# A recommendation tower on one Trainium2 core: the second layer turned round, and the last layer moved from TensorE to VectorE

## The chip, the cores and the metric

The kernel runs on 1 core of a Trainium2 chip. The metric is the device time of one execution in microseconds (us). Before the change, three executions gave 216.30, 216.43 and 393.03 us; the median is 216.43 us.

## The reference: what is computed

For 2048 samples, 39 ids each look up a row of 64 numbers in one of 39 tables. The rest is float32 arithmetic:

```python
s = sum(x, axis=-1)                       # 39 sums for each sample
z = s[:, ROW] * s[:, COL]                 # 741 products of pairs
h = concatenate([z, dense_ctx], axis=1)   # 757 columns
h = maximum(h @ W_top1 + b_top1, 0)       # 512
h = maximum(h @ W_top2 + b_top2, 0)       # 256
y = h @ W_top3                            # 1 number for each sample
```

The output is y, 2048 numbers. This case is about the last two lines.

## The kernel before

The samples are taken in 8 chunks of 256 (`CHUNK`), each of 2 tiles of 128 (`TPC`). Each engine has its own program, written out in order by hand, and the engines hand over by semaphores. An engine never passes a wait in its own program, so the order in which `step(c)` calls its parts on an engine decides what stands behind what.

- **Front.** SyncE (SP) loads small tables, sums their rows on VectorE (DVE), loads the weights of the layers, and later loads four tables of 12500 rows in sixteen pieces (`medium`). GpSimd (POOL) gathers the rows of the other tables by indirect DMAs. The order of the loads on SP's queue: the small tables, w1 and w2, the selection matrices, then four small transfers counted by `ld_small_w` (dense columns, ones, b2, w3), then the pieces of the medium tables. Pieces 6 and later wait until VectorE has made the low parts of all weights (`weights_rest(3)`, line 606, in step 0), since they overwrite the staging space.
- **Before the loop on VectorE.** `medium_low()` (lines 580 to 584), the wait for `ld_small_w`, then step 0, which begins with one `sum_piece` (line 693) and `weights_rest(0)` (line 596).
- **A step.** TensorE (PE) transposes the sums of chunk c (line 818) and selects row factors (825) and column factors (837); VectorE multiplies them (`products`, 662 to 666); ScalarE (ACT) rounds the products to the high part `z_hi` (425 to 429), VectorE forms the low part `z_lo` (672 to 678). The first layer (850) is three matmuls for each block: high by high, low by high, high by low, 24 matmuls for each third of the contraction. ScalarE makes `h1_hi` (435) and VectorE `h1_lo` (686).
- **Second layer** (`layer2`, 870). It is run one step late: `layer2(c-1)` stands in step c between the first and the second selection of columns. Its output has the 256 hidden units on partitions, in two halves, and the 256 samples along the row: 4 blocks of the contraction by 2 halves by 3 matmuls of 256 columns, 24 in all.
- **ScalarE's part of it** (`hidden2`, 441). Two activations add b2, which lies along the partitions, clip at zero and write `h2_s`. In ScalarE's order they stand between `round_products(c, 0)` and `round_products(c, 1)`, and in step 1 behind 32 row sums (`place(1)`, line 398).
- **Last layer** (`layer3`, 879). Two tiles by two halves, plain float32 matmuls of one column, 4 calls that show as 8 matmuls in the trace. It stands in TensorE's order behind the first third of `layer1(c)`. ScalarE copies the two columns out (`result`, 446).
- **Look-ups.** Between these parts TensorE looks up the small and medium tables of chunk c+1 (795, 803) and VectorE picks the row in each group of 32 (`pick`, 624 to 638), sums the gathered rows (590) and cuts the sums into three bf16 parts (`cut_step_sums`, 647 to 653) on which the transposition of the next step waits.
- **The bank.** Bank 7 (`B_H2`) is shared by the second layer, the last layer and the broadcast for the medium tables (`medium_hot`, 786 and 392). `y_copied` tells TensorE that it is free again.
- **The end.** After step 7 come `layer2(7)`, `hidden2(7)`, `layer3(7)`, `result(7)` and a store of the last two columns.

The calls that matter stand in this order on VectorE and TensorE:

```python
# VectorE: step(c)
products(c, 2); products_rest(c, 1); place(3); products_rest(c, 2)
# TensorE: step(c)
select_col(c, 0); place(1); layer2(c - 1); place(2); select_col(c, 1)
...
layer1(c, 0); layer3(c - 1); place(5); layer1(c, 1); place(6)
```

Of the kernel before, what the change touches and what calls it, by code (L numbers as in the profile page):

```python
# [9 lines left out]
P = 128  # L10
# [3 lines left out]
H1, H2 = 512, 256  # L14
# [51 lines left out]


# [21 lines left out]
SK = PARTS * NF  # L89
ROUND = 12582912.0  # L90
# [67 lines left out]
def tower(nc, ids_sample, ids_gather, ids_field, group_rows, medium, gathered, dense_t, ones_t, w1, w2, b2, w3,  # L158
# [8 lines left out]
    with ctx:  # L167
        def sb(name, shape, dt):
            return ctx.enter_context(nc.sbuf_tensor(name, shape, dt))

        def sem(name):
            return ctx.enter_context(nc.semaphore(name))
# [55 lines left out]
        w3_s = sb("w3_s", [P, H2 // P], fp32)  # L228
        b2_s = sb("b2_s", [P, H2 // P], fp32)
        h1_hi = sb("h1_hi", [P, H1 // P, CHUNK], fp32r)  # L230
        h1_lo = sb("h1_lo", [P, H1 // P, CHUNK], fp32r)
        h2_s = sb("h2_s", [P, H2 // P, CHUNK], fp32)
# [64 lines left out]
        h2_relu = sem("h2_relu")  # L297
        y_ready = sem("y_ready")
# [4 lines left out]
        M1, M2 = H1 // P, H2 // P  # L303
# [7 lines left out]
        def _(sp):  # L311
# [14 lines left out]
            sp.dma_start(b2_s[:, :], b2).then_inc(ld_small_w, 16)  # L326
# [42 lines left out]
        def _(act):  # L369
# [68 lines left out]
            def hidden2(c):  # L438
                act.wait_ge(h2_ready, c + 1)
                for m in range(M2):  # L440
                    nc.scalar.activation(h2_s[:, m, :], ps[:, B_H2, m * CHUNK:(m + 1) * CHUNK], ACT.Relu,
                                         bias=b2_s[:, m:m + 1]).then_inc(h2_relu, 1)

            def result(c):
                act.wait_ge(y_ready, c + 1)
                nc.scalar.activation(y_s[:, c * TPC:(c + 1) * TPC], ps[:, B_Y, 0:TPC], ACT.Copy).then_inc(y_copied, 1)

# [11 lines left out]
            def step(c):  # L459
                last = c == CHUNKS - 1  # L460

                def place(n):
                    if not last:
                        some_rows(ROWS[c][n])

                parts_by_field(c)
                row_factor(c)
                place(0)
                round_products(c, 0)
                place(1)  # L470
                if c:
                    hidden2(c - 1)
                round_products(c, 1)
                place(2)
                round_products(c, 2)
                if c:
                    result(c - 1)
                place(3)
                for n in fills_of(c + 2):
                    medium_hot(n)  # L480
                hidden1(c)
                if not last:
                    some_rows(ROWS[c][4])
                    rows_through(dense(c + 2) - 1)
# [3 lines left out]
            hidden2(CHUNKS - 1)  # L488
            result(CHUNKS - 1)

        @block.vector
        def _(dve):
# [196 lines left out]

            def sum_piece(m, piece):  # L690
                lo, hi = PIECES[piece]
                dve.wait_ge(ld_med[m * NP + piece], 16)
                nc.vector.tensor_reduce(sums[:, m * MR + lo:m * MR + hi],  # L693
                                        piece_rows(m, piece, lo, hi).rearrange("p (r d) -> p r d", d=DIM),
                                        AX.X, ALU.add).then_inc(med_used, 1)
# [20 lines left out]
            def step(c):  # L716
# [26 lines left out]
                products_rest(c, 1)  # L743
                place(3)
                products_rest(c, 2)
                if last:
                    return
# [13 lines left out]
            dve.wait_ge(ld_small_w, 16 * NSW)  # L761
            for c in range(CHUNKS):
                step(c)
            hidden_rest(CHUNKS - 1)

        @block.tensor
        def _(pe):
# [89 lines left out]
            def layer2(c):  # L857
                if c == 0:
                    pe.wait_ge(w_lo_ready, NZ + 1)
                else:  # L860
                    pe.wait_ge(y_copied, c)

                pe.wait_ge(mhot_ready, sum(f[0] <= c + 2 for f in FILLS))
                for k in range(M1):
                    if k % 2 == 0:
                        pe.wait_ge(h1_lo_ready, c * (M1 // 2) + k // 2 + 1)
                    for m in range(M2):
                        to = slice(m * P, (m + 1) * P)
                        for i, (w, v) in enumerate(((w2_hi, h1_hi), (w2_hi, h1_lo), (w2_lo, h1_hi))):
                            ins = nc.tensor.matmul(ps[:, B_H2, m * CHUNK:(m + 1) * CHUNK], w[:, k, to], v[:, k, :],  # L870
                                                   start=k == 0 and m == 0 and i == 0, stop=k == M1 - 1 and i == 2,
                                                   skip_group_check=True)
                ins.then_inc(h2_ready, 1)

            def layer3(c):
                pe.wait_ge(h2_relu, c * M2 + M2)
                for t in range(TPC):
                    for k in range(M2):
                        ins = nc.tensor.matmul(ps[:, B_Y, t:t + 1], h2_s[:, k, t * P:(t + 1) * P], w3_s[:, k:k + 1],  # L879
                                               start=k == 0, stop=k == M2 - 1)  # L880
                ins.then_inc(y_ready, 1)
# [10 lines left out]
            def step(c):  # L892
# [19 lines left out]
                if c:  # L912
                    layer3(c - 1)
# [10 lines left out]
            layer3(CHUNKS - 1)  # L924
# [90 lines left out]
```

## Time and profile before

| what | value |
|---|---|
| median of three executions | 216.43 us |
| the profiled execution's own time | 216.56 us |
| its span, first to last instruction | 214.8 us |
| share of the span busy: PE, DVE, ACT, POOL | 75%, 76%, 42%, 64% |
| granted TensorE clock, mean over the span | 0.885 |
| DMA moved | 29.20 MB |

The span is 1.8 us shorter than the time of the same execution; what lies outside it is start and end of the program. "Busy" counts compute instructions only. No engine is busy all the time: the limit changes from stage to stage, so the mean shares don't say what an edit is worth. The chain of waits and the timeline of a single stage do.

### The profile page before, as it was taken

To read this page: it belongs to the slowest core of one execution; us is meant where nothing else is said; L and a number is where in the kernel's file an instruction comes from. 1 tells how busy PE (TensorE), PEld (TensorE's weight loads), DVE (VectorE), ACT (ScalarE), POOL (GpSimd) and SP (SyncE) were. 2 spreads that over 40 slices of the span, in tenths; PEclk is the share of its full clock that TensorE was granted. 3 is DMA by queue.
4 is the path that set the end of the run, shared out by engine and by line. 5 is a ranking of instruction groups with operands and counts; after the bars stand their busy time and mean duration, and the time that the engine had idled before them with its cause. 6 is when DMAs were issued, how large, how long until landed. Compare 5 with 4: busy or idle time off the path is not lost.

```text
span 214.8 us, 3862 instructions
## 1 busy us (share of the span) xinstructions
PE 161.5 (75%) x1446; PEld 143.7 (67%) x1446; DVE 162.3 (76%) x333; ACT 90.5 (42%) x329; POOL 138.4 (64%) x144
## 2 busy tenths in 40 slices
PE   0198953071599294897896998899889899987994
PEld 0032143051599193896896897899779799986993
DVE  3989986799999589799978888558768858954320
ACT  2099941511383958793214232431352143134121
POOL 4977777777777777777777777777777777100000
PEclk9997558555569859999999999999999999999998
DMA  5999999991129998111111111111111111000000
GB/s 164 408 425 417 347 363 324 413 384 31 31 40 385 417 419 351 34 29 24 24 35 25 28 24 30 28 24 29 29 27 26 28 31 24 15 0 0 4 0 0
DMA packets 10052, 29.20 MB, mean 136 GB/s; under 512 B 3953, under 2 KB 4209, under 8 KB 8881
## 3 DMA queue, kind: packets, MB, share of 16 engines
q1 hardware_dynamic: 4930, 24.02, 29.1%
q0 software_dynamic: 4480, 4.60, 9.7%
q10 hardware_dynamic: 624, 0.35, 0.6%
q8 instruction: 11, 0.18, 0.3%
q14 instruction: 7, 0.06, 0.1%
HBM read 28.95 MB, written 0.01 MB: 135 GB/s over the span
## 4 chain that ended last, share of the span: by engine, by line
PE 47%; DVE 18%; POOL 11%; DMA 8%; ACT 8%; issue 7%; DVEq 0%
PE ps L850 29%; POOL grows L359 11%; PE ps L870 5%; DVE sums L693 4%; DMA stage<-medium 4%; DVE ps L624 4%; PE ps L795 4%; ACT stage L398 3%; DMA grows<-gathered,ids_g 3%; PE ps L879 3%; DVE ps L662 2%; PE ps L837 2%; PE ps L803 2%; DVE z_lo L672 1%; ACT mhot L392 1%
## 5 line engine op out<-in xcount | busy, mean ns | idle before, releaser
L359 POOL DMA_INDIRECT grows<-gathered,ids_g x140 | 138.2, 987 | 44.8 <-issue 42.4
L850 PE MATMUL ps<-z_hi,w_hi 128*128 128x256 f32 x192 | 57.2, 298 | 0.1
L850 PE MATMUL ps<-z_lo,w_hi 128*128 128x256 f32 x192 | 55.4, 288 | 0.0
L850 PE MATMUL ps<-z_hi,w_lo 128*128 128x256 f32 x192 | 55.2, 288 | 0.0
L850 PEld LDWEIGHTS ps<-z_hi,w_hi 128*128 128x128 f32 x192 | 37.9, 197 | 0.3 <-DVE z_lo L672 0.2
L850 PEld LDWEIGHTS ps<-z_lo,w_hi 128*128 128x128 f32 x192 | 37.9, 197 | 0.0
L850 PEld LDWEIGHTS ps<-z_hi,w_lo 128*128 128x128 f32 x192 | 37.8, 197 | 0.0
L624 DVE COPY_PREDICATED ps<-bits,ps 128x352 f32<-128x352 int32 (+25 forms) x75 | 31.7, 422 | 5.0 <-PE ps L795 2.7
L795 PE MATMUL ps<-blocks,hot 128*128 128x128 bf16 (+2 forms) x384 | 25.9, 233 | 11.2 <-DVE s_raw L636 4.6
L795 PEld LDWEIGHTS ps<-blocks,hot 128*128 128x128 bf16 (+2 forms) x384 | 24.3, 110 | 12.4 <-DVE s_raw L636 5.0
L775 PE MATMUL ps<-quot,onehot_w 96*128 96x512 f16 (+2 forms) x32 | 15.3, 584 | 11.0 <-DVE quot L510 10.0
L686 DVE SCALAR_TENSOR_TENSOR h_lo<-ps,h_hi 128x512 fp32r<-128x512 f32 x16 | 10.8, 689 | 15.7 <-ACT h_hi L435 15.7
L385 ACT ACTIVATE hot<-ps,part_c 128x512 bf16<-128x512 f32 (+2 forms) x32 | 18.5, 747 | 5.6 <-PE ps L775 5.6
L870 PE MATMUL ps<-h_hi,w_hi 128*128 128x256 f32 x64 | 19.6, 307 | 0.7 <-DVE h_lo L686 0.7
L542 DVE TENSOR_REDUCE h_s<-low 128x32 f32<-128x2048 f32 (+2 forms) x8 | 18.3, 2282 | 1.8 <-DMA low<-group_rows 1.8
L870 PE MATMUL ps<-h_hi,w_lo 128*128 128x256 f32 x64 | 18.8, 294 | 0.0
L870 PE MATMUL ps<-h_lo,w_hi 128*128 128x256 f32 x64 | 18.8, 294 | 0.0
L775 PEld LDWEIGHTS ps<-quot,onehot_w 96*128 96x128 f16 (+2 forms) x32 | 4.3, 136 | 21.6 <-issue 11.3
L662 DVE TENSOR_TENSOR ps<-rowv,ps 128x512 f32<-128x512 f32 x16 | 11.0, 692 | 9.4 <-PE ps L837 8.0
L693 DVE TENSOR_REDUCE sums<-low 128x25 f32<-128x1600 f32 (+1 forms) x10 | 17.7, 1800 | 0.0
L425 ACT ACTIVATE z_hi<-ps 128x512 fp32r<-128x512 f32 x16 | 9.5, 597 | 19.4 <-DVE ps L662 19.1
L435 ACT ACTIVATE h_hi<-ps 128x512 fp32r<-128x512 f32 x16 | 9.5, 596 | 19.0 <-PE ps L850 19.0
(75 smaller groups left out, 249.3 us busy)
## 6 DMA issues: line engine op xcount, KB each, us to landing
low<-group_rows SPq DMA_DIRECT2D x7, 1024.0 KB, 10.2
low<-medium SPq DMA_DIRECT2D x8, 800.0 KB, 11.0
low<-medium SPq DMA_DIRECT2D x4, 768.0 KB, 12.4
stage<-medium SPq DMA_DIRECT2D x4, 768.0 KB, 7.6
grows<-gathered,ids_g POOLq DMA_INDIRECT x140, 2.5
stage<-w SPq DMA_DIRECT2D x1, 1536.0 KB, 12.3
low<-group_rows SPq DMA_DIRECT2D x1, 640.0 KB, 9.9
stage<-w SPq DMA_DIRECT2D x1, 512.0 KB, 15.3
```

The costliest lines, as they stand in the source:

```text
L359: nc.gpsimd.indirect_dma_start(out=grows[:, c % SLOTS, t, j, :], out_offset=None, in_=gathered[j], in_offset=bass.IndirectOffsetOnAxis(ap= ...
L385: nc.scalar.activation(hot[0:used, g, b * 512:(b + 1) * 512], ps[0:used, at % HOT_BANKS, :], ACT.Relu, bias=bias_a[0:used, :] if g < NGA e ...
L425: nc.scalar.activation(z_hi[:, 2 * k:2 * k + 2, :], halves(COL_BANK[k]), ACT.Copy).then_inc(z_hi_ready, 1)
L542: nc.vector.tensor_reduce(small_sums[0:used, g * R:(g + 1) * R], rows[0:used, g % RING, :].rearrange("p (r d) -> p r d", d=DIM), AX.X, ALU ...
L624: ins = nc.vector.copy_predicated(x[:, :, :, 0:k], bits[:, at, 0:nb, 4 - level:5 - level].broadcast_to([P, nt, nb, k]), x[:, :, :, k:2 * k])
L662: nc.vector.tensor_tensor(halves(col), rowv[:, :].unsqueeze(1).broadcast_to([P, 2, CHUNK]), halves(col), ALU.mult).then_inc(z_ready, 1)
L686: nc.vector.scalar_tensor_tensor(out=h1_lo[:, both, :], in0=halves(B_H1 + pair), scalar=0.0, in1=h1_hi[:, both, :].bitcast(fp32), op0=ALU.max,
L693: nc.vector.tensor_reduce(sums[:, m * MR + lo:m * MR + hi], piece_rows(m, piece, lo, hi).rearrange("p (r d) -> p r d", d=DIM), AX.X, ALU.a ...
L775: nc.tensor.matmul(ps[0:used, at % HOT_BANKS, :], onehot_w[0:QK, g, 0:used], quot[:, b * 512:(b + 1) * 512], start=True, stop=True).then_i ...
L795: ins = nc.tensor.matmul(x[:, first * R:(first + n) * R], hot[0:used, g, at:at + P], blocks[0:used, a, g, 0:n * R], start=a == 0, stop=a = ...
L850: ins = nc.tensor.matmul(ps[:, B_H1 + m // 2, m % 2 * CHUNK:(m % 2 + 1) * CHUNK], w[0:n, kc, to], v[0:n, kc, :], start=kc == 0 and m % 2 = ...
L870: ins = nc.tensor.matmul(ps[:, B_H2, m * CHUNK:(m + 1) * CHUNK], w[:, k, to], v[:, k, :], start=k == 0 and m == 0 and i == 0, stop=k == M1 ...
```

## The change

The second layer swaps its operands. The samples of a tile become the stationary side, so the output has 128 samples on partitions and the 256 hidden units along the row; again 24 matmuls of 256 columns for a chunk. The bias, which now lies along the row, is put into the bank ahead by one matmul for each tile with 33 rows: ones on the stationary side, and on the moving side the rounded bias in row 0 and its remainder in row 32. VectorE makes these two parts once, in `bias_parts`, between the wait for `ld_small_w` and step 0. The last layer becomes one VectorE instruction for each tile: it clips the bank at zero, multiplies by w3, which is repeated on all partitions, and sums along the row into `y_s`. `hidden2` and ScalarE's `result` are gone, and so is `layer3` on TensorE. VectorE's `result(c-1)` stands behind `products_rest(c, 1)` and ahead of `place(3)` and `products_rest(c, 2)`. The load of w3 grows from 1 KB to 128 KB, that of b2 from 1 KB to 50 KB.

```diff
+RESULT_EARLY = True
+K2 = 33
...
-        w3_s = sb("w3_s", [P, H2 // P], fp32)
-        b2_s = sb("b2_s", [P, H2 // P], fp32)
+        w3_s = sb("w3_s", [P, H2], fp32)
+        b2_raw = sb("b2_raw", [K2, H2 + P], fp32)
+        b2_parts = sb("b2_parts", [K2, H2 + P], fp32r)
...
-            sp.dma_start(b2_s[:, :], b2).then_inc(ld_small_w, 16)
+            sp.dma_start(b2_raw[:, :], b2).then_inc(ld_small_w, 16)
             sp.dma_start(w3_s[:, :], w3).then_inc(ld_small_w, 16)
...
 # ScalarE
-            def hidden2(c):
-                act.wait_ge(h2_ready, c + 1)
-                for m in range(M2):
-                    nc.scalar.activation(h2_s[:, m, :], ps[:, B_H2, m * CHUNK:(m + 1) * CHUNK], ACT.Relu,
-                                         bias=b2_s[:, m:m + 1]).then_inc(h2_relu, 1)
-            def result(c):
-                act.wait_ge(y_ready, c + 1)
-                nc.scalar.activation(y_s[:, c * TPC:(c + 1) * TPC], ps[:, B_Y, 0:TPC], ACT.Copy).then_inc(y_copied, 1)
...
 # VectorE
+            def bias_parts():
+                link(nc.vector.tensor_copy(b2_parts[:, :], b2_raw[:, :]))
+                nc.vector.tensor_tensor(b2_parts[K2 - 1:K2, 0:H2], b2_raw[K2 - 1:K2, 0:H2],
+                                        b2_parts[K2 - 1:K2, 0:H2].bitcast(fp32), ALU.subtract).then_inc(b2_ready, 1)
+            def result(c):
+                dve.wait_ge(h2_ready, c + 1)
+                for t in range(TPC):
+                    ins = nc.vector.scalar_tensor_tensor(
+                        out=h2_s[:, t, :], in0=ps[:, B_H2, t * H2:(t + 1) * H2], scalar=0.0, in1=w3_s[:, :],
+                        op0=ALU.max, op1=ALU.mult, accum_out=y_s[:, c * TPC + t:c * TPC + t + 1])
+                ins.then_inc(y_copied, 1)
...
                 products_rest(c, 1)
+                if c and RESULT_EARLY:
+                    result(c - 1)
                 place(3)
                 products_rest(c, 2)
...
             dve.wait_ge(ld_small_w, 16 * NSW)
+            bias_parts()
             for c in range(CHUNKS):
                 step(c)
             hidden_rest(CHUNKS - 1)
+            result(CHUNKS - 1)
...
 # TensorE, layer2(c)
+                pe.wait_ge(b2_ready, 1)
+                for t in range(TPC):
+                    nc.tensor.matmul(ps[:, B_H2, t * H2:(t + 1) * H2], b2_parts[:, H2:], b2_parts[:, 0:H2],
+                                     start=t == 0, stop=False, skip_group_check=True)
                 for k in range(M1):
                     if k % 2 == 0:
                         pe.wait_ge(h1_lo_ready, c * (M1 // 2) + k // 2 + 1)
-                    for m in range(M2):
-                        to = slice(m * P, (m + 1) * P)
-                        for i, (w, v) in enumerate(((w2_hi, h1_hi), (w2_hi, h1_lo), (w2_lo, h1_hi))):
...
+                    for t in range(TPC):
+                        here = slice(t * P, (t + 1) * P)
+                        for i, (v, w) in enumerate(((h1_hi, w2_hi), (h1_hi, w2_lo), (h1_lo, w2_hi))):
+                            ins = nc.tensor.matmul(ps[:, B_H2, t * H2:(t + 1) * H2], v[:, k, here], w[:, k, :],
+                                                   start=False, stop=k == M1 - 1 and i == 2, skip_group_check=True)
                 ins.then_inc(h2_ready, 1)
-            def layer3(c):
...
                 layer1(c, 0)
-                if c:
-                    layer3(c - 1)
...
             layer2(CHUNKS - 1)
-            layer3(CHUNKS - 1)
```

## Rows read from the trace of the kernel before

**Rows 1.** The page, part 1: busy time, share of the span, instructions.
```profile
PE 161.5 (75%) x1446; PEld 143.7 (67%) x1446; DVE 162.3 (76%) x333; ACT 90.5 (42%) x329; POOL 138.4 (64%) x144
```
**Rows 2.** Busy time by stretch: PE, PEld, DVE, ACT, POOL, granted clock, DMA share, GB/s.
```profile
89.00:104.40 15.40, 12.68 (x120) 11.96 (x121) 14.51 (x22) 10.41 (x54) 11.59 (x13) 1.00 0.14 27
137.30:156.40 19.10, 17.44 (x189) 16.88 (x189) 12.99 (x33) 6.04 (x15) 14.40 (x16) 1.00 0.14 27
```
**Rows 3.** The chain of waits, steps 2 to 7: start us, us, what.
```profile
107.66 0.79 PE ps L879 x8
...
109.91 2.95 PE ps L850 x24
...
114.16 2.89 PE ps L850 x24
...
152.97 2.89 PE ps L850 x24
...
201.00 0.78 PE ps L879 x8
```
**Rows 4.** The chain of waits, its end.
```profile
207.71 3.04 PE ps L870 x24
...
210.77 0.85 ACT h_s L441 x2
...
211.66 1.07 PE ps L879 x8
...
212.75 0.17 ACT y_s L446
```
**Rows 5.** Timeline, 44 to 63 us: start us, us, engine, what, idle before.
```profile
45.00 1.82 DVE L693 TENSOR_REDUCE sums<-low 128x25 f32<-128x1600 f32 x1
47.33 0.38 ACT L420 ACTIVATE rowv<-ps 128x256 f32<-128x256 f32 x1 [2.00 <-PE ps L825]
47.87 0.69 DVE L662 TENSOR_TENSOR ps<-rowv,ps 128x512 f32<-128x512 f32 x1
...
61.65 1.22 DVE L606 TENSOR_TENSOR w_lo<-stage,w_hi 128x1024 fp32r<-128x1024 f32 x1
62.90 0.33 SPq L341 DMA_DIRECT2D stage<-medium  x1
```
**Rows 6.** The chain of waits, 78 to 89 us.
```profile
78.02 9.24 DMA stage<-medium
...
87.28 1.07 ACT stage L398 x8
88.36 0.72 ACT h_s L441 x2
```
**Rows 7.** VectorE's timeline, in steps 1, 2 and 4.
```profile
89.59 0.69 DVE L672 TENSOR_TENSOR z_lo<-ps,z_hi 128x512 fp32r<-128x512 f32 x1 [1.00 <-ACT z_hi L425]
...
107.31 0.41 DVE L666 TENSOR_TENSOR z_last<-rowv,ps 101x256 f32<-101x256 f32 x1
107.64 0.68 DVE L672 TENSOR_TENSOR z_lo<-ps,z_hi 128x512 fp32r<-128x512 f32 x1
...
109.95 2.14 DVE L624 COPY_PREDICATED ps<-bits,ps 128x576 f32<-128x576 int32 x5 [0.71 <-PE ps L795]
...
116.07 0.24 DVE L653 TENSOR_TENSOR s_cut<-s_rest,s_cut 128x78 bf16<-128x78 f32 x1
...
153.60 0.24 DVE L653 TENSOR_TENSOR s_cut<-s_rest,s_cut 128x78 bf16<-128x78 f32 x1
```
**Rows 8.** Groups by line and shape: busy us, mean ns of one, idle before.
```profile
L398 ACT ACTIVATION_READ_ACCUMULATOR stage<-stage 128x1 f32 x48 | 9.1, 189 | 0.0
...
L665 DVE TENSOR_TENSOR ps<-rowv,ps 128x256 f32<-128x256 f32 x8 | 3.4, 424 | 1.8 <-PE ps L837 1.8
...
L510 DVE SCALAR_TENSOR_TENSOR quot<-quot 32x2048 f16<-32x2048 f16 x1 | 2.3, 2283 | 0.0
...
L508 DVE TENSOR_SCALAR quot<-stage,field_c 32x2048 f16<-32x2048 f32 x1 | 1.3, 1275 | 0.0
```

More of the change, by code:

```diff
@@ L227, in tower @@
         w2_lo = sb("w2_lo", [P, H1 // P, H2], fp32r)
-        w3_s = sb("w3_s", [P, H2 // P], fp32)
-        b2_s = sb("b2_s", [P, H2 // P], fp32)
+        w3_s = sb("w3_s", [P, H2], fp32)
+        b2_raw = sb("b2_raw", [K2, H2 + P], fp32)
+        b2_parts = sb("b2_parts", [K2, H2 + P], fp32r)
         h1_hi = sb("h1_hi", [P, H1 // P, CHUNK], fp32r)
         h1_lo = sb("h1_lo", [P, H1 // P, CHUNK], fp32r)
-        h2_s = sb("h2_s", [P, H2 // P, CHUNK], fp32)
+        h2_s = sb("h2_s", [P, 2, CHUNK], fp32)
         small_sums, small_rest = h2_s[:, 0, 0:NG * R], h2_s[:, 1, 0:NG * R]
@@ L296, in tower @@
         h2_ready = sem("h2_ready")
-        h2_relu = sem("h2_relu")
-        y_ready = sem("y_ready")
+        b2_ready = sem("b2_ready")
         y_copied = sem("y_copied")
@@ L302, in tower @@
         QB = BATCH // 512
-        M1, M2 = H1 // P, H2 // P
+        M1 = H1 // P
         NZ = (KC + 1) // 2
@@ L470, in step @@
                 place(1)
-                if c:
-                    hidden2(c - 1)
                 round_products(c, 1)
@@ L475, in step @@
                 round_products(c, 2)
-                if c:
-                    result(c - 1)
                 place(3)
@@ L487, in _ @@
                 step(c)
-            hidden2(CHUNKS - 1)
-            result(CHUNKS - 1)
         @block.vector
@@ L743, in step @@
                 products_rest(c, 1)
+                if c and RESULT_EARLY:
+                    result(c - 1)
                 place(3)
                 products_rest(c, 2)
+                if c and not RESULT_EARLY:
+                    result(c - 1)
                 if last:
@@ L866, in layer2 @@
                         pe.wait_ge(h1_lo_ready, c * (M1 // 2) + k // 2 + 1)
-                    for m in range(M2):
-                        to = slice(m * P, (m + 1) * P)
-                        for i, (w, v) in enumerate(((w2_hi, h1_hi), (w2_hi, h1_lo), (w2_lo, h1_hi))):
-                            ins = nc.tensor.matmul(ps[:, B_H2, m * CHUNK:(m + 1) * CHUNK], w[:, k, to], v[:, k, :],
-                                                   start=k == 0 and m == 0 and i == 0, stop=k == M1 - 1 and i == 2,
-                                                   skip_group_check=True)
-                ins.then_inc(h2_ready, 1)
-            def layer3(c):
[L876 to L881, printed above, removed]
+                    for t in range(TPC):
[3 more added lines that the diff above has]
+                                                   start=False, stop=k == M1 - 1 and i == 2, skip_group_check=True)
+                ins.then_inc(h2_ready, 1)
             pe.wait_ge(blocks_ready, 1)
@@ L911, in step @@
                 layer1(c, 0)
-                if c:
-                    layer3(c - 1)
                 place(5)
@@ L977 @@
     arrays["ones_t"] = np.ones((1, BATCH), f32)
-    arrays["b2"] = np.ascontiguousarray(np.asarray(inputs["b_top2"]).reshape(H2 // P, P).T)
-    arrays["w3"] = np.ascontiguousarray(np.asarray(inputs["W_top3"]).reshape(H2 // P, P).T)
+    arrays["b2"] = np.zeros((K2, H2 + P), f32)
+    arrays["b2"][[0, K2 - 1], :H2] = np.asarray(inputs["b_top2"])
+    arrays["b2"][:, H2:] = 1
+    arrays["w3"] = np.tile(np.asarray(inputs["W_top3"]).reshape(1, H2), (P, 1))
     c_field = np.zeros((NL, 3), f32)
```

## The prediction

> **What bounds the kernel now.** I read the page first. TensorE and VectorE are busy for 75% and 76% of the span [rows 1], so the mean doesn't say which one an edit has to relieve. I then split the span into stretches. In the stretch around step 1's end VectorE is busy for 14.51 of 15.40 us and TensorE for 12.68; in step 4 it is TensorE with 17.44 of 19.10 us, and VectorE has 12.99 [rows 2]. Both stretches show a granted clock of 1.00. Then I followed the chain of waits through each stage, to see whose time it is. Up to 87 us the chain is front work: VectorE in step 0, then a transfer of the medium tables that lands at 87.26 [rows 6]. From there to about 104 us it runs on ScalarE and VectorE. From step 2's middle on it is TensorE's, and the last layer lies on it in each of steps 2 to 7: six times some 0.79 us, of which the first and the last are shown [rows 3]. The end is a relay of four pieces [rows 4]. So an edit that relieves TensorE and loads VectorE pays from 104 us on, and costs before it.
>
> **TensorE, steps 2 to 7.** `layer3` goes: 6 × 0.79 = 4.74 us off the chain [rows 3]. The second layer keeps its count, 24 matmuls of 256 columns with 24 weight loads, so the swap of sides is costed at nothing. Two bias matmuls of 256 columns come in. I price them at 0.12 each, since 24 matmuls of that width take 2.95 us [rows 3], so 0.24 a chunk; they have 33 rows instead of 128, and the bounds are 0.1 below (hidden by the wait for `h1_lo`) and 0.4 above (no overlap with their neighbours). In steps 2 and 3 the second layer runs while VectorE is late, so the cover there is VectorE's picking and adding of pieces. In step 6 most of it is covered the same way; I count 0.1. In steps 4, 5 and 7 it is on the chain: 3 × 0.24 = 0.72. In steps 4 and 5 the pick starts 0.24 later and the look-up behind it, no longer covered by `layer3`, then waits about 0.1: 0.2 together. TensorE's sum: −4.74 + 0.72 + 0.1 + 0.2 = −3.72 us.
>
> **VectorE's new pair.** Each `result` is two instructions that read 128x256 from the bank and sum along the row. The nearest row is the product of the same shape from the same memory, 424 ns [rows 8]; back to back such rows start 0.33 apart (107.31 and 107.64) [rows 7]. The sum along the row is not shown on VectorE. ScalarE's form of it issues a second instruction, of 189 ns by itself [rows 8], though eight of these instructions take 1.07 us together, 0.13 each [rows 6]. So a pair costs from 2 × 0.33 = 0.66 to 2 × (0.42 + 0.19) = 1.22 us; I take 0.9, two starts of 0.33 and two reads of about 0.1. The Trainium skill, page "VectorE: DVE Perf Modes", section "Two Vector instructions with no wait between them", says that an operation which also writes out its accumulator is two instructions; no row here has one on VectorE. Who waits behind the pair: `products_rest(c, 2)`, a pick, and the cuts on which the next transposition waits. Its own wait is already met: the second layer is done before VectorE can have `products(c, 1)`.
>
> - Step 2: after its z_lo part at 107.64 VectorE had 0.15 us of waiting for ScalarE and 0.71 for the look-up [rows 7]. TensorE's look-up now ends 0.79 earlier, so the pick starts some 0.1 us earlier than before and the last cut, which began at 116.07, ends near 116.2. TensorE's last third ended at 117.05, now 116.26 [rows 3]. They meet, so 0.79 is saved, with no room left.
> - Step 4: the last cut ended at 153.84 [rows 7], TensorE's last third at 155.86 [rows 3], 2.0 us later. With 0.55 less on TensorE, 0.9 more on VectorE and 0.3 of VectorE's waiting used up, 0.9 us of room stays. Steps 3, 5 and 6 look alike, with room from 0.4 to 0.9. Nothing.
>
> **The front.** Here VectorE's added work is bare. `rowv` is ready at 47.71 and VectorE starts the first product at 47.87, straight behind other work; it then runs without a pause to `weights_rest(3)` at 61.65, and the medium pieces are issued 0.03 after that ends, at 62.90 [rows 5]. So `bias_parts`, which goes in just ahead of 45.00, delays the whole stream and its landing. It is a copy of 384 elements a row and a subtraction of 256, one after the other. Copy: 2048 elements took 1.28 us in a one-source instruction [rows 8], which gives 0.24 for 384; at the two-source rate of 424 ns for 256 it would be 0.6. Subtraction: 0.33 to 0.42. With the link between them, 0.6 to 1.05; I take 0.75, as the copy has one source, and zero as the low end should the stream have slack that I don't see. The larger loads, some 180 KB on SP's queue, land well before VectorE waits for them, and I cost them at nothing; at most they delay the first gathers by 0.4.
>
> **Step 1.** ScalarE works at the chain: the rows of the last piece, then `hidden2` with 0.72 us, then the high part [rows 6]. Without `hidden2`, VectorE's z_lo, which waited 1.00 us, starts at 88.87 instead of 89.59 [rows 7]. Then the pair of 0.9 comes in ahead of the last third. VectorE was never idle again until step 2's look-up, so 0.9 − 0.72, less a few hundredths of hand-over, gives +0.13 us.
>
> **The end.** Now: two activations 0.85, last layer 1.07, copy 0.17, with the hand-overs 2.15 us after the second layer [rows 4]. After: the pair, 0.9, with one hand-over. The bias matmuls add 0.24, of which 0.1 disappears in a wait for the second `h1_lo` (3.04 for 24 matmuls against 2.89) [rows 3, 4]. So −1.25 + 0.15 = −1.1 us.
>
> **The sum.** −3.72 + 0.75 + 0.13 − 1.1 = −3.94 us, against the profiled execution's 216.56: 212.6. That execution lies 0.13 above the median, so I say 212.5, 1.8% below 216.43.
>
> **Rivals.**
>
> 1. *The pair is dearer.* For: no row shows VectorE's accumulating form, and step 2 has no room. Against: 424 ns for the plain one. With a pair of 1.4 instead of 0.9, step 1, step 2 and the end each pay 0.5, the others stay in their room: 214.1 us. The Trainium skill, page "Vector Engine (DVE) Microarchitecture Reference", section "Points that are easy to get wrong", says that this form with two non-bf16 sources in SBUF halves its throughput, as nothing is left for the accumulator. Here one source is in PSUM; and a form with two f16 sources in SBUF, though without a sum, took 2283 ns for 2048 elements, 1.1 ns each [rows 8], which isn't halved. By the rule's rate, were it to hold here too, the pair would be about 1.4.
> 2. *The front is cheaper than thought.* If the stream of pieces hides `bias_parts` and the pair is 0.7, it is 212.5 − 0.75 − 3 × 0.2: 211.2 us. For it: many transfers queue behind one another between 63 and 87 us, and the last is issued at 78.02, long before it lands [rows 6]. Against: their start hangs on VectorE.
> 3. *TensorE's time is taken by new waits.* In steps 2 to 7 the freed 0.79 is followed by a wait for a pick, a z_lo or a cut that was hidden under `layer3`. If nearly all steps do so, the end's 1.1 and the front's costs are what stays: about 216 us. Against: room of 0.9 in step 4; for: two of six steps have none.
> 4. *Slower: VectorE becomes the bound in every step.* The price decides. Step 1, step 2 and the end pay the whole excess x over 0.9, four steps pay x − 0.8. The gain of 3.9 is gone at x = 1.0, a pair of 1.9; 2% slower needs 8.3 us, x = 1.65, a pair of 2.55, so 1.3 us for each instruction: 221 us. That is three times the plain row of its shape [rows 8], and I see no reason for it.
>
> **Chances.** My forecast 0.55, rival 1 0.17, rival 2 0.14, rival 3 0.10, rival 4 0.04. The forecast's own range is 211.6 to 213.5, from the bounds of the pair (three times −0.24 or +0.32), of `bias_parts` (−0.15 or +0.3) and the bias matmuls, not all at one end. For 8 in 10 it takes in rivals 1 and 2: 210.9 to 214.9. What this measurement can tell from no change is 2%, a time under 212.1 or over 220.8. About a third of my forecast and all of rival 2 lie under 212.1: faster 0.35, slower 0.04, within 2% 0.61.
>
> **What would show it.** In the profile after: no rows of `layer3`; a pair on VectorE in each step, its starts 0.45 apart; the first product 0.75 later than 47.87 and the first piece issued near 63.6; the last piece landing near 88.0; the steps from 4 on shorter by 0.45 to 0.8; under 1 us from the last matmul to the last VectorE instruction. I am wrong if VectorE's cuts end after TensorE's last third in steps 3 to 6, if the pair is over 1.2, or if the 24 matmuls of the second layer take more than 2.9 us with the samples as weights.

## The result, and the profile after

| | before | after |
|---|---|---|
| median of 7 executions | 217.41 us | 214.51 us |
| lowest and highest | 216.30 to 393.03 | 213.56 to 215.40 |
| the profiled execution's own time | 216.56 | 214.51 |
| its span | 214.8 | 212.7 |

The ratio is 0.9891 with a 95% interval from 0.9858 to 0.9924: the change makes the kernel 1.1% faster, by 2.4 us, and the interval lies clear of 1, though the change is smaller than 2%. The ratio compares executions in the fast state alone, so the one of 393.03 us is left out, and the median of the other six is 216.94. The forecast was 1.8%, a ratio of 0.982, which lies outside the interval. The time lies above the forecast's own range, 211.6 to 213.5, and within the wide one, 210.9 to 214.9, near its upper end. About half of the gain that the sum promised isn't there: between the two profiled executions it is 2.05 us, where the sum said 3.94.

The page, part 1, of the kernel after (busy time, share of the span, instructions):

```profile
PE 160.1 (75%) x1398; PEld 139.9 (66%) x1398; DVE 167.9 (79%) x367; ACT 83.2 (39%) x305; POOL 138.0 (65%) x144
```

Against [rows 1] VectorE has 5.6 us more, ScalarE 7.3 less, and TensorE, which lost eight matmuls a chunk and got two, only 1.4 less. That is the first sign: the last layer's 0.79 us a chunk should have shown as more. To see where the time went, I cut the execution at a point that comes once in each step, the start of ScalarE's `s_parts` activation, which follows the transposition. A step's length is the distance from one to the next; the last row runs to the end of the execution, measured by its own time.

| stretch | before | after | change | the sum said |
|---|---|---|---|---|
| start to step 3 | 117.56 | 117.76 | +0.20 | +0.09 |
| step 3 | 19.75 | 18.88 | −0.87 | −0.79 |
| steps 4 and 5 | 38.13 | 38.40 | +0.27 | −0.90 |
| step 6 | 16.90 | 16.43 | −0.47 | −0.69 |
| step 7 and the end | 24.22 | 23.04 | −1.18 | −1.65 |

Steps 4 and 5 became longer, not shorter. These are the two starts between which step 4 lies, in the timeline of ScalarE, first before, then after:

```profile
137.31 0.38 ACT L413 ACTIVATE s_parts<-ps 117x256 bf16<-117x256 f32 x1
...
156.38 0.38 ACT L413 ACTIVATE s_parts<-ps 117x256 bf16<-117x256 f32 x1
```

```profile
136.64 0.38 ACT L419 ACTIVATE s_parts<-ps 117x256 bf16<-117x256 f32 x1
...
155.85 0.38 ACT L419 ACTIVATE s_parts<-ps 117x256 bf16<-117x256 f32 x1
```

The chain of waits of the kernel after shows what lies in that step (start, us, what; lines 877 and 885 are the bias matmuls and the second layer, 614 the pick, 813 the look-up of the medium tables):

```profile
137.58 0.43 PE ps L877 x2
138.00 3.06 PE ps L885 x24
...
143.04 0.91 DVE ps L614
...
146.21 0.69 PE ps L813 x12
```

The two bias matmuls take 0.43 us of the chain, and the second layer 3.06, where 24 matmuls of this width take 2.89 to 2.95 in [rows 3] and the second layer itself took 2.82 in step 4 before. VectorE's pick, which before stood beside TensorE's work, is now a piece of the chain. TensorE's timeline at this place gives the detail (start, us, instruction, idle before):

```profile
137.07 0.28 PE L835 MATMUL ps<-s_parts,select_w 117*128 117x256 bf16 x1 [0.85 <-ACT s_parts L419]
137.19 0.38 PE L847 MATMUL ps<-s_parts,select_w 117*128 117x256 bf16 x2
137.50 0.50 PE L877 MATMUL ps<-b_parts 33*128 33x256 f32 x2
137.93 0.38 PE L885 MATMUL ps<-w_hi,h_hi 128*128 128x256 f32 x1
138.16 0.28 PE L885 MATMUL ps<-w_lo,h_hi 128*128 128x256 f32 x1
```

From 138.16 on a matmul starts every 0.12 us. Before it, from the first selection of columns at 137.19 to the pair, to the second layer's first matmul and to its second, the starts are 0.31, 0.43 (for two) and 0.23 apart.

The front and the end, in VectorE's timeline and in the chain:

```profile
44.96 0.50 DVE L682 CAST b_parts<-b_raw 33x384 fp32r<-33x384 f32 x1
45.49 0.41 DVE L683 TENSOR_TENSOR b_parts<-b_raw,b_parts 1x256 fp32r<-1x256 f32 x1
45.94 1.82 DVE L697 TENSOR_REDUCE sums<-low 128x25 f32<-128x1600 f32 x1
...
48.81 0.69 DVE L652 TENSOR_TENSOR ps<-rowv,ps 128x512 f32<-128x512 f32 x1
```

```profile
206.54 0.43 PE ps L877 x2
206.97 3.08 PE ps L885 x24
...
210.07 0.42 DVE h_s L689
...
210.50 0.34 DVE h_s L689 x2
```

The bias parts push the first piece from 45.00 to 45.94 and the first product from 47.87 to 48.81 [rows 5], the whole 0.94. At the end one pair replaces the relay of [rows 4]. The pair in VectorE's timeline in step 1, and then in the groups by line and shape (busy us, mean ns, idle before):

```profile
90.08 0.41 DVE L689 SCALAR_TENSOR_TENSOR h_s<-ps,w_s 128x256 f32<-128x256 f32 x1
90.42 0.08 DVE L689 DVE_READ_ACCUMULATOR h_s<-ps,w_s 128x1 f32 x1
90.42 0.42 DVE L689 SCALAR_TENSOR_TENSOR h_s<-ps,w_s 128x256 f32<-128x256 f32 x1
...
90.76 0.42 DVE L666 TENSOR_TENSOR z_lo<-ps,z_hi 128x256 fp32r<-128x256 f32 x1
```

```profile
L689 DVE SCALAR_TENSOR_TENSOR h_s<-ps,w_s 128x256 f32<-128x256 f32 x16 | 6.1, 416 | 2.2 <-PE ps L885 2.2
...
L689 DVE DVE_READ_ACCUMULATOR h_s<-ps,w_s 128x1 f32 x16 | 1.3, 82 | 0.0
```

### The profile page after: what moved, and what is told of

It reads as the page before. It is cut to its first block, busy times and chain, and to the rows that moved or that the text cites. A ratio compares the mean times of both kernels' runs of the same rounds, so it can differ in the third digit from the quotient of the medians.

```text
span 212.7 us, 3776 instructions
## 1 busy us (share of the span) xinstructions
PE 160.1 (75%) x1398; PEld 139.9 (66%) x1398; DVE 167.9 (79%) x367; ACT 83.2 (39%) x305; POOL 138.0 (65%) x144
## 4 chain that ended last, share of the span: by engine, by line
PE 43%; DVE 18%; DMA 11%; POOL 11%; ACT 8%; issue 7%; SPq 0%; DVEq 0%
PE ps L860 22%; POOL grows L365 11%; PE ps L885 9%; DMA stage<-medium 7%; DVE ps L614 5%; PE ps L805 5%; ACT stage L404 3%; DMA grows<-gathered,ids_g 3%; DVE sums L697 3%; PE ps L813 2%; PE ps L847 2%; DVE ps L652 2%; ACT low L404 1%; ACT mhot L398 1%; PE ps L796 1%
## 5 line engine op out<-in xcount | busy, mean ns | idle before, releaser
L860 PE MATMUL ps<-z_hi,w_hi 128*128 128x256 f32 x192 | 56.4, 294 | 0.9 <-DVE z_lo L662 0.9
L860 PE MATMUL ps<-z_lo,w_hi 128*128 128x256 f32 x192 | 54.8, 285 | 0.0
L860 PEld LDWEIGHTS ps<-z_hi,w_hi 128*128 128x128 f32 x192 | 37.4, 195 | 1.1 <-DVE z_lo L662 1.1
L860 PEld LDWEIGHTS ps<-z_lo,w_hi 128*128 128x128 f32 x192 | 37.4, 195 | 0.0
L860 PEld LDWEIGHTS ps<-z_hi,w_lo 128*128 128x128 f32 x192 | 37.3, 194 | 0.0
L885 PE MATMUL ps<-w_hi,h_hi 128*128 128x256 f32 x64 | 20.7, 324 | 0.9 <-DVE h_lo L676 0.9
L885 PE MATMUL ps<-w_lo,h_hi 128*128 128x256 f32 x64 | 19.7, 308 | 0.0
L885 PE MATMUL ps<-w_hi,h_lo 128*128 128x256 f32 x64 | 19.5, 305 | 0.0
```

The lines of the kernel that those rows point to most:

```text
L860: ins = nc.tensor.matmul(ps[:, B_H1 + m // 2, m % 2 * CHUNK:(m % 2 + 1) * CHUNK], w[0:n, kc, to], v[0:n, kc, :], start=kc == 0 and m % 2 = ...
L885: ins = nc.tensor.matmul(ps[:, B_H2, t * H2:(t + 1) * H2], v[:, k, here], w[:, k, :], start=False, stop=k == M1 - 1 and i == 2, skip_group ...
```

## The experiments

The theory after reading the two traces (A) is that the bias matmuls, priced 0.24 a chunk, cost some 0.66, because they have 33 rows between neighbours of 117 and 128; and where a look-up stands behind a pick, part of the freed 0.79 turns into a wait. The rivals are that the price is right (B), that the swap of sides is what costs (C), that VectorE bounds more steps than thought, and that the front costs more. Times are medians, ratios are to the kernel before in the same job, with 95% intervals. What settles most of them is the length of step 4, taken as in the table above: 19.07 us before, 19.21 after. In kernels with the same pair it repeats to 0.02 us, while the times of the kernel after lie up to 1.8 us apart.

**e1, without the bias matmuls.** b2 is left out of the output.

```diff
 # TensorE, layer2(c)
-                for t in range(TPC):
-                    nc.tensor.matmul(ps[:, B_H2, t * H2:(t + 1) * H2], b2_parts[:, H2:], b2_parts[:, 0:H2],
-                                     start=t == 0, stop=False, skip_group_check=True)
...
-                                                   start=False, stop=k == M1 - 1 and i == 2, skip_group_check=True)
+                                                   start=k == 0 and t == 0 and i == 0, stop=k == M1 - 1 and i == 2, ...)
```

> The changed kernel without its two bias matmuls in each chunk; the second layer's first matmul clears the bank instead. It leaves b2 out of the output. Theory A (the bias matmuls are the term that was too small: in the changed kernel 0.43 us for themselves, 0.17 ahead of them and some 0.05 behind, 0.66 a chunk, and 0.27 for the wait for the pick that they bring in steps 4 and 5): steps 4, 5 and 7 are shorter by 0.7 to 0.9 each and the end by 0.4, together 2.5 to 3 us, 211.8 where the changed kernel has 214.5. Theory B (as in the prediction, 0.24 a chunk): 1.0 us, 213.5. Theory C (the swap of sides is what costs): the second layer from its first matmul to the next selection of columns stays over 3.1 us and the time over 214.

Measured: 212.36 us, ratio 0.9809 (0.9784 to 0.9833), against 0.9891 of the kernel after. Step 4 is 18.60 long, step 5 18.57, 0.61 and 0.62 less than after, step 6 0.41 less, step 7 and the end 0.96 less. So it is the bias matmuls: 2.6 us by these stretches and some 2.1 by the medians, between A's 2.5 to 3 and B's 1.0. (This execution reached step 3 0.33 us later than the one of the kernel after.) From the first selection of columns to the second matmul of the second layer (137.53 to 137.87) there is 0.34 us, as in the kernel before, where that is 137.86 to 138.20. The swap of sides costs at most 0.05 us in a step (18.60 here, 18.55 in e5 below, with the old sides); C falls. The wait for the pick, which A had put down to the bias matmuls, is still there without them: the chain goes through VectorE's pick in steps 4 and 5 here too.

**e4, the same matmuls over 128 rows.** The added rows are zeros.

```diff
-K2 = 33
+K2 = 128
+KLO = 32          # the remainder stays in row 32
```

> The changed kernel with the bias matmuls over 128 rows instead of 33 (rows of zeros added). Theory A1 (the change between a matmul of 33 rows and one of 128 costs, the weights of the next can't be loaded ahead): the pair of bias matmuls falls from 0.43 to about 0.24 us, the first matmul of the second layer starts 0.12 and not 0.23 ahead of the second one, and the time is about 1 us lower. Theory A2 (the cost is the switch itself, or number of matmuls): the rows don't change.

Measured: 212.90 us, ratio 0.983 (0.9803 to 0.9856). TensorE's timeline of this kernel at the same place:

```profile
137.77 0.28 PE L836 MATMUL ps<-s_parts,select_w 117*128 117x256 bf16 x1 [0.85 <-ACT s_parts L420]
137.89 0.38 PE L848 MATMUL ps<-s_parts,select_w 117*128 117x256 bf16 x2
138.03 0.48 PE L878 MATMUL ps<-b_parts 128*128 128x256 f32 x2
138.35 0.28 PE L886 MATMUL ps<-w_hi,h_hi 128*128 128x256 f32 x1
138.46 0.28 PE L886 MATMUL ps<-w_lo,h_hi 128*128 128x256 f32 x1
```

Here the starts are 0.14, 0.32 and 0.11 apart: from the first selection of columns to the second layer's second matmul it is 0.57 us instead of 0.97. Step 4 is 18.82 long, 0.39 less than after and 0.22 more than with no bias matmul. So two bias matmuls as such cost 0.22, the 0.24 of the prediction, and their 33 rows another 0.39. A1 holds, A2 falls: four times the rows take less time.

**e11 and e12, where it changes.** The same with 96, 97, 64 and 65 rows.

```diff
-K2 = 128
+K2 = 96            # 97, 64, 65
```

> The changed kernel with the bias matmuls over 96 rows. In the one with 128 rows the pair took 0.32 us up to the second layer's first matmul and that was followed by the next after 0.12, where 33 rows took 0.43 and 0.23 with a gap of 0.17 ahead. Theory A (all four groups of 32 rows have to be used for the weights of one to be loaded ahead of the other; the neighbours have 117 and 128 rows, so all four): 96 rows behave like 33, the second layer starts 0.43 behind the pair, the time is near that of the changed kernel, 214.6. Theory B (it goes by the number of rows, little by little): 96 rows come out near 128, 0.34.

> The same with 97 rows. Theory A: one row more reaches the fourth group, so it behaves like 128 rows, the pair up to the second layer's first matmul takes 0.32, about 213 us. Theory B: no difference from 96 rows.

> The changed kernel with the bias matmuls over 64 rows. Theory A (up to 64 rows a matmul uses the array in another form than over 64, and a change of form between neighbours keeps the next weights from being loaded ahead): as with 33 rows, 0.43 us from the pair to the second layer's first matmul, 0.22 to the next, step 4 some 19.2 us long, about 214.5. Theory B (it grows with the rows missing): between, about 213.7.

> The same over 65 rows. Theory A: as with 128 rows, 0.32 us from the pair to the second layer's first matmul, 0.12 to the next, step 4 some 18.8 us long, 212.8 to 213.5. Theory B: no difference from 64 rows.

| rows | 33 | 64 | 65 | 96 | 97 | 128 |
|---|---|---|---|---|---|---|
| step 4, us | 19.21 | 19.21 | 18.82 | 18.82 | 18.82 | 18.82 |
| median, us | 214.51 | 214.85 | 212.53 | 212.76 | 213.83 | 212.90 |

The first theory, that all four groups of 32 rows have to be in use, fell with 96 rows. The change comes all at once between 64 and 65. TensorE's timelines, first of the kernel with 64 rows, then of the one with 65:

```profile
138.29 0.50 PE L878 MATMUL ps<-b_parts 64*128 64x256 f32 x2
138.72 0.39 PE L886 MATMUL ps<-w_hi,h_hi 128*128 128x256 f32 x1
138.94 0.28 PE L886 MATMUL ps<-w_lo,h_hi 128*128 128x256 f32 x1
```

```profile
137.77 0.48 PE L878 MATMUL ps<-b_parts 65*128 65x256 f32 x2
138.09 0.28 PE L886 MATMUL ps<-w_hi,h_hi 128*128 128x256 f32 x1
138.21 0.28 PE L886 MATMUL ps<-w_lo,h_hi 128*128 128x256 f32 x1
```

One row more, and 0.39 us less in the step. The ratios of the neighbours, 0.9911 (0.9883 to 0.9939) with 64 rows and 0.9817 (0.9785 to 0.9850) with 65, are apart by their intervals. The 97 rows' time is scattered (0.9824 to 0.9902, which overlaps with both), so it decides nothing, but its steps are as long as those of 65, 96 and 128.

The weight loads at the same place (PEld) show what the wider gaps consist of, first with 64 rows, then with 65:

```profile
138.29 0.29 PEld L878 LDWEIGHTS ps<-b_parts 64*128 64x128 f32 x2 [0.21 <-issue]
138.72 0.19 PEld L886 LDWEIGHTS ps<-w_hi,h_hi 128*128 128x128 f32 x1
```

```profile
137.74 0.30 PEld L878 LDWEIGHTS ps<-b_parts 65*128 65x128 f32 x2
137.97 0.19 PEld L886 LDWEIGHTS ps<-w_hi,h_hi 128*128 128x128 f32 x1
138.09 0.19 PEld L886 LDWEIGHTS ps<-w_lo,h_hi 128*128 128x128 f32 x1
```

With 65 rows the second layer's first weights are loaded at 137.97, 0.12 us ahead of their matmul at 138.09. With 64 rows the pair's first load starts with its matmul (both at 138.29), and so does the second layer's first (both at 138.72). Inside the pair the load is ahead again, at 138.40 for the matmul at 138.51. The pair's two matmuls start 0.22 apart with 64 rows and 0.20 with 65, so the small matmuls themselves are hardly slower. What costs is that the weights aren't loaded ahead at the two borders between at most 64 rows and more. Why the chip does so at a border no run shows.

**e3, the bias matmuls behind the transposition.**

```diff
 # TensorE, step(c)
                 transpose_sums(c)
+                if c:
+                    bias(c - 1)         # the two matmuls, with the waits of layer2(c - 1)
                 place(0)
```

> The changed kernel with the bias matmuls of the second layer placed directly behind the transposition, where TensorE waits 0.85 us for ScalarE's copy, and not ahead of the second layer; those of the last chunk stay. Theory A (they cost 0.66 where they stand and fit into the wait): steps 4, 5 and 7 are shorter by 0.5 to 0.9 each, 1.5 to 2.5 us together. Theory B (0.24 a chunk): 0.7 us. If leaving them out gives more than moving them, the difference is what the two changes of matmul kind cost wherever they stand.

Measured: 213.23 us, ratio 0.983 (0.9806 to 0.9853). Step 4 is 18.60 and step 5 18.56, exactly as with no bias matmul at all: with 33 rows they fit whole into the wait of 0.85 us for ScalarE's copy, of which 0.42 is left. In step 6 a look-up already fills that wait, and the move costs instead of saving: the step is 16.56 long, where it was 16.43 with the pair in its old place and 16.02 without it. By the times, moving the matmuls and adding rows can't be told apart.

**e2, the bias parts in VectorE's idle time.**

```diff
 # ScalarE's queue
+            act.dma_start(b2_raw[:, :], b2).then_inc(ld_b2, 16)
...
 # VectorE
+            dve.wait_ge(ld_b2, 16)
+            bias_parts()
             sum_gathered(0)
...
             dve.wait_ge(ld_small_w, 16 * NSW)
-            bias_parts()
```

> The changed kernel with b2 loaded on ScalarE's queue and its two parts made in VectorE's idle time before the first gathered sum (4.44 us in the changed kernel) instead of in front of step 0. Theory A (the front is bare, all of it passes through): the first product is back at 47.87 from 48.81, the last medium piece lands 0.6 to 0.9 earlier, the time is 0.6 to 0.9 lower. Theory B (the medium stream is limited by its transfers, so only part passes): the first product is 0.94 earlier, the time at most 0.3 lower.

Measured: 213.60 us, ratio 0.9861 (0.9838 to 0.9883). VectorE's timeline of this kernel:

```profile
35.07 0.33 DVE L683 CAST b_parts<-b_raw 33x384 fp32r<-33x384 f32 x1
35.44 0.42 DVE L684 TENSOR_TENSOR b_parts<-b_raw,b_parts 1x256 fp32r<-1x256 f32 x1
39.68 1.62 DVE L581 TENSOR_REDUCE s_raw<-grows 128x22 f32<-128x1408 f32 x1 [3.83 <-DMA grows<-gathered,ids_g]
...
48.98 0.69 DVE L653 TENSOR_TENSOR ps<-rowv,ps 128x512 f32<-128x512 f32 x1
```

The first product is at 48.98, not at 47.87 as I had expected. But the first gathered sum, on which all behind it hangs, started at 39.68 here, at 38.61 in the kernel after and at 38.59 before: the gather landed a microsecond later in this execution. From that sum to the first product it is 9.30 us here, 10.20 after and 9.28 before, so the 0.9 is back, and the last medium piece lands 48.47 us behind that sum, against 49.26 after and 48.67 before. That is A and not B: the stream of pieces hides little or none of it. The gain in the time, 0.9 to 1.0 us by the medians, is at the upper end of A, but the times alone don't show it, since the intervals overlap (0.9883 here and, for the kernel after in the next job, 0.9881 as the lower end).

**after_again, the kernel after once more.**

> The changed kernel once more, on the chip of its neighbours here. Theory A (the front's shift by run: the last gather of chunk 0 landed between 38.59 and 39.65 us in the kernels so far) moves the whole time by up to 1 us from run to run; 213.5 to 215. The fall of the granted clock to its lower level at 98.4 us in the changed kernel's profile was not there in three of four kernels with the same work around it; if it is by run and not by kernel, it can be missing here, and step 2 is then 0.3 us shorter.

Measured: 214.64 us, ratio 0.9899 (0.9881 to 0.9916): the result repeats. The first gathered sum started at 38.67 and the step lengths are the same to 0.02 us (18.90, 19.20, 19.21). The low clock at 98.4 us wasn't there (see the last section).

**e5, the kernel before without its last layer on TensorE.** y is not computed; ScalarE copies two columns of the bank.

```diff
-                act.wait_ge(y_ready, c + 1)
+                act.wait_ge(h2_relu, (c + 1) * M2)
...
-                if c:
-                    layer3(c - 1)
...
-            layer3(CHUNKS - 1)
```

> The kernel before with no last layer on TensorE: `layer3` is left out, ScalarE copies the two columns from the bank as they are, so y is not computed. Theory A (0.79 us a step are on the chain in steps 2 to 7, and some of it turns into waits for a pick in steps 4 and 5): steps 2, 3, 6 and 7 are shorter by 0.8, steps 4 and 5 by 0.5 to 0.8, the end by 1.1: together 5 to 5.7 us, 211 where the kernel before has 216.4 to 216.9. Theory B (rival 3, the freed time turns into new waits): 1.1 to 2.5 us.

Measured: 211.27 us, ratio 0.9737 (0.9719 to 0.9754), 5.5 us faster. Steps 3 and 6 are 0.87 shorter, steps 4 and 5 only 0.52 and 0.54. The chain of this kernel in step 4:

```profile
139.63 0.24 PE ps L837 x2
...
140.39 1.20 PE ps L795 x24
...
144.78 0.69 PE ps L803 x12
```

TensorE's timeline just ahead of that look-up:

```profile
144.38 0.28 PE L850 MATMUL ps<-z_hi,w_lo 128*128 128x256 f32 x1
144.78 0.39 PE L803 MATMUL ps<-sum_parts,mhot 128*128 128x98 bf16 x5
```

The look-up waits for the pick: it starts 0.39 us behind the matmul ahead of it, where such starts are otherwise 0.12 apart. (Its 12 matmuls take 0.69 us in the chain here and 0.54 before, but from start to start of the next group it is 0.53 and 0.52: they aren't slower, the chain counts them from another point.) So of 0.79 us some 0.27 goes to the pick, in steps 4 and 5 alone. There are neither bias matmuls nor a pair on VectorE in this kernel, so neither of them brings that wait. Rival 3 named the mechanism and had its size wrong: two steps of six, a third of the gain in each.

**e8, every pair twice.**

```diff
+                for to, y_to in ((spare, y_spare), (h2_s, y_s)):
                     for t in range(TPC):
```

> The changed kernel with every pair on VectorE issued twice, the first time into a spare buffer. Theory A (a pair costs 0.68 us, is bare in step 1 and at the end, and steps 3 to 6 have room): +0.7 in step 1, +0.3 to 0.7 in step 2, +0.7 at the end, 0 to 0.3 in the others, together 1.7 to 2.4 us over the changed kernel. Theory B (VectorE bounds every step, rival 4's mechanism): +0.68 in each of eight places, 5.4 us.

Measured: 216.54 us, ratio 0.9977 (0.9960 to 0.9994), 1.9 us over the kernel after of the same job. Steps 3, 4, 5 and 6 are 18.90, 19.20, 19.19 and 16.43 long, to 0.02 us as with one pair: VectorE has room there for another 0.68 us. It pays in steps 1 and 2, together 1.72 more than in after_again, and 0.70 in step 7 and the end. The 1.72 is more than the expected 1.0 to 1.4; part of it can be the clock, which shows its lower level from 100.7 to 104.1 us in this profile and not in that of after_again.

**e7, the pair behind the last third's low part.**

```diff
-RESULT_EARLY = True
+RESULT_EARLY = False
```

> The changed kernel with VectorE's pair behind `products_rest(c, 2)` and a pick, in place of ahead of them. The broadcast for the medium tables waits for it through `y_copied`. Theory A (VectorE has room in steps 3 to 6, the place hardly matters there, but in step 2 TensorE's broadcast behind the middle third then waits for a pair that stands behind a pick of 2.1 us): the z_lo of the last third comes 0.68 earlier, which nobody waits for, and the broadcast up to 1 us later in steps 2 to 5: 0 to 1.5 us slower. Theory B (the pair's place costs the changed kernel time on the last third): faster by up to 0.7 us.

Measured: 214.34 us, ratio 0.9894 (0.9871 to 0.9917): no difference. The gain of B isn't there, and neither is A's slower broadcast. I had put a pick at `place(3)` on VectorE; none stands there, so the pair moved past 0.68 us of work only, and nobody waits for either.

**e9 and e10, put together.** e9 has the 128 rows and the bias parts in the idle time; e10 has also the matmuls behind the transposition.

> The changed kernel with the 128 rows and the bias parts in the idle time, the bias matmuls left ahead of the second layer. Theory A (rows and place work on the same cost; what the place adds is the 0.24 that the pair still takes in steps 4, 5 and 7, or less): 0.3 to 0.9 us over the one with all three edits, 211.8 to 212.4.

> The changed kernel with three edits: the bias parts made in VectorE's idle time before the first gathered sum, the bias matmuls over 128 rows, and placed behind the transposition. Theory A: against the changed kernel the front gives 0.6 to 0.9, each of steps 4, 5 and 7 0.5 to 0.8 and the end 0.3: together 2.7 to 3.5 us, 211 to 211.8. Rows and place work on the same cost, so together they give hardly more than either alone.

Measured: e9 211.88 us, ratio 0.9767 (0.9745 to 0.9790); e10 211.52 us, ratio 0.9747 (0.9728 to 0.9766). e10 has steps 4 and 5 of 18.59 and 18.60 us, and 2.88 for the last 24 matmuls. Its step 6 is 16.33 long against e9's 16.06, so there the place costs 0.27, as in e3. It is 2.5% faster than the kernel before, where the change as made gives 1.1%, with nothing left out. That what separates e9 and e10 is more than noise isn't shown: their intervals overlap.

## Why the prediction came out half right

**What failed: the price of the bias matmuls.** The step that failed is this term of TensorE's sum. The prediction took 0.24 a chunk, from matmuls with 128 rows, noted the 33 rows and put the bounds at 0.1 and 0.4. It is 0.61, outside them (e1), of which 0.22 is the two matmuls and 0.39 the two borders between 33 rows and the neighbours' 117 and 128 (e4, e12). I had treated fewer rows as less or equal work, and bounded the lack of overlap for the pair alone and not for the neighbours on both sides. It is missed in steps 4, 5 and 7 on the chain. In step 6, priced 0.1, it costs 0.41, 16.43 us against 16.02 without (e1). The cover that I counted on was there, some 0.2 us: with 128 rows the step is 16.06 (e4), and only 0.04 of 0.22 is left. It didn't reach for 0.61. In all the prediction had 0.97 us for the bias matmuls, the end included, and they took 2.6. The sign that the prediction named, over 2.9 us for the second layer, did show (3.06), but not because of the swap of sides: without neighbours of 33 rows it is 2.86 in step 4 of e1 and 2.88 at the end of e10. The nearest row for a term is the one with the same number of rows beside other neighbours, and there was none; the interval should have said so.

**The wait for the pick.** Priced 0.1 a step in steps 4 and 5; it is 0.27 (e5). The prediction tied it to a pick that the bias matmuls delay. They have no part in it, as e1 and e5 wait as long without them: the pick starts when TensorE's first look-up of the step ends, and with `layer3` gone the next look-up comes before the pick has ended. Together with the bias this turned a forecast of −0.45 a step into +0.14.

**The front.** 0.94 us instead of 0.75, inside the bounds of 0.6 to 1.05. The copy took 0.50, where the prediction took its rate from a one-source instruction, 0.24, and had 0.6 as the bound; in VectorE's idle time, in e2, the same copy took 0.33. That it is bare was right: e2 gives it back. The last medium piece landed at 87.87 and, in after_again, at 88.25, where the prediction said 88.0.

**The pair.** 0.68 instead of 0.9, near the low bound, in step 1, step 2 and at the end. The read of the accumulator starts at the same time as the next instruction (90.42 and 90.42), so it adds nothing between them, where the prediction had added 0.1 for each. The Trainium skill's page "VectorE: DVE Perf Modes", section "Two Vector instructions with no wait between them", says that it is an instruction of its own; the trace agrees, with 82 ns. The accumulating form took 416 ns with one source in PSUM, and the plain product of the same shape 424 [rows 8]. The rule of the Trainium skill, page "Vector Engine (DVE) Microarchitecture Reference", section "Points that are easy to get wrong", says that this form halves its throughput with two non-bf16 sources in SBUF; no run here has that case.

**What held.** The last layer's 0.79 us lay on the chain in steps 2 to 7, and its removal gives all of it in steps 2, 3, 6 and 7 (e5: step 2 is 0.79 shorter, steps 3 and 6 0.87 each). The last VectorE instruction now ends 0.8 us behind the last matmul. VectorE has room in steps 3 to 6 (e8), so rival 4 was rightly small. The swap of sides costs next to nothing (e1).

**Steps 1 and 2: a good number, partly by luck.** The shift at step 3's start is +0.20 where the sum said +0.09. In the profile after, two departures cancel: VectorE's last cut of step 1 ended 0.63 us later than before (95.20 against 94.57), not the 0.88 of the sum, and from there to the end of step 2's last third it took 0.43 less, not 0.79, in part because of the low clock at 98.4 us (see the last section). In after_again, without that low clock, the two are +0.96 and −0.81, so the terms themselves held.

**The rivals.** The time, 214.51, lies nearest to rival 1's 214.1, but a pair of 1.4 us, its cause, wasn't there: the pair took 0.68. That the wide range, which was drawn to take in rivals 1 and 2, holds the time is luck too. Rival 2's cheap pair came (0.68 for 0.7), its hidden front didn't (e2).

Why 1.1% and not 1.8%: steps 4 and 5 miss 1.17 us, step 6 0.22, step 7 and the end 0.47, and what lies before step 4 0.03, together 1.89 of the 3.94. The bias matmuls alone account for 1.6 of it (2.6 less 0.97) and the pick for some 0.3; what is left nearly cancels.

## What to carry to other kernels

A matmul with few rows between matmuls with many isn't cheap. In this kernel (float32, 128 stationary and 256 moving columns, neighbours of 117 and 128 rows) the limit lies between 64 and 65 rows, and rows of zeros that lift a small matmul over it saved 0.39 us at each place, with no cost that shows. Put a small preparing matmul into a wait that TensorE has anyway, but look at each step: where the wait was already filled, in step 6, the move cost 0.13 us. Put a one-time preparation into the wait for the first transfer. When a piece is taken off an engine, ask which hand-over it covered: here a third of the gain went to a pick in two steps of six.

## What the runs showed of the hardware that was not expected

- **64 and 65 rows.** Weight loads of 33 rows were no slower than others. In the kernel after, by line and shape:

```profile
L885 PEld LDWEIGHTS ps<-w_hi,h_hi 128*128 128x128 f32 x64 | 13.9, 218 | 2.1 <-DVE h_lo L676 1.1 <-issue 0.2
...
L877 PEld LDWEIGHTS ps<-b_parts 33*128 33x128 f32 x16 | 2.6, 200 | 1.6 <-issue 1.5
```

  The cost shows as idle time named "issue" ahead of the pair (1.5 us in eight chunks) and as wider starts behind it, and not in the duration of a load. The Trainium skill, page "TensorE: Matmul & The Clock Gate", section "The mechanism", lists that a weight load overlaps with matmuls in flight only when it goes to another group of rows. Here loads of 0.19 us into all 128 rows stand 0.12 us apart beside their matmuls (137.97 and 138.09 with 65 rows), so they overlap within the same rows; the measurement decides. The same section also says that a load into the background weight buffer is pulled ahead of matmuls in flight, and with that the trace agrees. What wasn't loaded ahead were the first weights at a border between at most 64 rows and more.
- **The clock of a stretch differs between executions of one kernel.** The same stretch of the kernel after, first in the profile after, then in after_again (PE busy, PEld, DVE, ACT, POOL, granted clock):

```profile
98.40:101.90 3.50, 2.65 (x12) 2.66 (x13) 3.50 (x5) 0.60 (x1) 2.59 (x4) 0.59 0.11 22
```

```profile
98.40:101.90 3.50, 2.81 (x22) 2.61 (x22) 3.50 (x5) 0.86 (x2) 2.59 (x4) 1.00 0.16 28
```

  At 1.2 GHz the second layer's matmuls start 0.21 us apart there, at 2.4 GHz 0.12; just ahead TensorE had waited 0.90 us for VectorE's low part in the one and 0.69 in the other. It cost 0.37 us: from VectorE's low part ahead of the second layer (98.51 and 98.84) to the start of step 3 (117.76 and 117.72) it is 19.25 us in the one and 18.88 in the other. At the lower level the chain goes through the second layer there, 4.54 us for its 24 matmuls; at the higher one it stays on VectorE.
- **The first gather.** The first gathered sum, which waits for its landing, started between 38.6 and 39.7 us among the kernels, with the same work ahead of it in most. A difference under 1 us between two profiled executions has to be read from a point behind it.
